# Moving one split item per chunk from GpSimd to VectorE, with new start and end code, in a CIN and MLP tower kernel

**Trace summary.** One profiled execution on the slowest core, in us unless ns is written; L12 is line 12 of the kernel. 1 busy time (PEld: TensorE's weight loads), 2 busy tenths in 40 slices (PEclk: granted clock), 3 DMA queues, 4 the chain that ended last, 5 costly groups with the idle time before them and its releaser, 6 DMA issues. The chain is left out here.

```text
span 2488.0 us, 35325 instructions
## 1 busy us (share of the span) xinstructions
PE 2374.3 (95%) x8296; PEld 1533.2 (62%) x8296; DVE 2218.6 (89%) x2071; ACT 1407.8 (57%) x1571; POOL 2141.6 (86%) x1332
## 2 busy tenths in 40 slices
PE   0699999999999999999999999999999999999999
PEld 0366666666666666666666666666666666666655
DVE  0599999999999999999999999999999999999971
ACT  1265555656555565655556555565655556565554
POOL 6589999899998999999998999999999999976660
PEclk9999999999999999999999999999999999999999
DMA  2777667766766776677677667667666676666620
GB/s 64 196 205 205 194 192 211 194 185 205 204 189 188 208 204 193 198 204 200 189 209 195 191 196 204 203 187 212 206 187 190 207 201 193 203 202 196 196 88 0
DMA packets 166678, 466.05 MB, mean 187 GB/s; under 512 B 53470, under 2 KB 67934, under 8 KB 158947
## 3 DMA queue, kind: packets, MB, share of 16 engines
q1 hardware_dynamic: 133592, 348.37, 50.6%
q10 hardware_dynamic: 13020, 111.62, 11.6%
q0 software_dynamic: 19968, 5.15, 2.6%
HBM read 455.13 MB, written 9.84 MB: 187 GB/s over the span
## 5 line engine op out<-in xcount | busy, mean ns | idle before, releaser
L333 POOL TENSOR_TENSOR lo<-prod,hi 128x1024 fp32r<-128x1024 f32 x576 | 1383.6, 2404 | 135.2 <-ACT hi L698 70.5
L598 DVE TENSOR_TENSOR prod<-x0rep,maps 128x1024 f32<-128x1024 f32 x896 | 1064.1, 1215 | 25.8 <-DMA x0rep<-x0rows 19.1
L801 PE MATMUL ps_z<-prod,w_sb 128*128 128x512 f32 (+1 forms) x2176 | 1011.3, 594 | 15.4 <-DVE prod L578 15.4
L698 ACT ACTIVATE hi<-prod 128x1024 fp32r<-128x1024 f32 x576 | 610.3, 1060 | 458.3 <-DVE prod L598 434.7
L843 PE MATMUL ps_z<-hi,w_lo 128*128 128x512 f32 x1792 | 764.5, 427 | 4.8 <-ACT hi L698 3.4
L817 PE MATMUL ps_z<-lo,w_hi 128*128 128x512 f32 x1792 | 696.4, 470 | 30.0 <-POOL lo L333 28.6
L469 POOL DMA_INDIRECT emb<-tbl,ids_sb x624 | 601.0, 963 | 126.0 <-issue 102.3
L843 PE MATMUL ps_z<-hi,w_hi 128*128 128x512 f32 x1792 | 708.6, 395 | 0.0
L801 PEld LDWEIGHTS ps_z<-prod,w_sb 128*128 128x128 f32 (+1 forms) x2176 | 412.2, 190 | 366.7 <-issue 307.0
L598 DVE TENSOR_TENSOR ps_v<-x0rep,maps 128x1024 f32<-128x1024 f32 x384 | 470.6, 1226 | 87.9 <-issue 61.9
L698 ACT ACTIVATE hi<-ps_v 128x1024 fp32r<-128x1024 f32 x384 | 393.2, 1024 | 203.5 <-DVE ps_v L598 192.3
(11 more groups left out here) (60 smaller groups left out, 648.8 us busy)
## 6 DMA issues: line engine op xcount, KB each, us to landing
x0rep<-x0rows SPq DMA_DIRECT2D x640, 256.0 KB, 4.3
x0rep<-x0rows SPq DMA_DIRECT2D x1280, 128.0 KB, 4.4
x0rot<-x0rows ACTq DMA_DIRECT2D x62, 1638.0 KB
emb<-tbl,ids_sb POOLq DMA_INDIRECT x624
x0rows<-x0stack ACTq DMA_DIRECT2D x62, 78.0 KB
x0rows<-x0stack ACTq DMA_DIRECT2D x62, 42.0 KB
x0rep<-w_split SPq DMA_DIRECT2D x1, 1920.0 KB, 8.1
logits<-logit SPq DMA_DIRECT2D x15, 128.0 KB, 4.2
```

Source lines behind the costliest of these rows:

```text
L333: op(low, product, high.bitcast(F32), ALU.subtract).then_inc(done, 1)
L598: nc.vector.tensor_tensor(out, pair(parity, j), twice(maps), ALU.mult) \
L698: nc.scalar.activation(hi[:, split_slot(q, c, k, HIS), :, :], product_of(q, c, k), ACT.Copy).then_inc(s_hi, 1)
L801: last = nc.tensor.matmul(z[:, :], w[0:rows, tile, :], x[0:rows, i, :], start=first and i == 0, stop=final and i == len(tiles) - 1)
```

**Starting point.**

| what | us |
|---|---|
| median of the runs | 2489.52 |
| the profiled execution's own time / its span | 2489.7 / 2488.0 |
| TensorE busy | 2374.3 (95%) |
| VectorE busy | 2218.6 (89%) |
| GpSimd busy | 2141.6 (86%) |
| ScalarE busy | 1407.8 (57%) |
| TensorE's low passes (L817) waiting for GpSimd's lo, total | 28.6 |
| VectorE idle ahead of its ps_v products (L598), total | 87.9 |
| TensorE waiting for the first spread (emb_rot), once | 60.5 |
| granted TensorE clock, mean | 0.999 |

**Reference program.**

```python
e = jnp.stack([tbl_f[ids[:, f]] for f in range(39)], axis=1)      # (2048, 39, 16)
x0 = xk = e
for idx, (W, b) in enumerate([(w0, b0), (w1, b1), (w2, b2)]):
    z = relu(jnp.einsum('bhd,bkd,hks->bsd', x0, xk, W) + b[None, :, None])
    if idx != 2:
        xk = z[:, :64, :]
        direct.append(z[:, 64:, :])
    else:
        direct.append(z)
z = jnp.sum(jnp.concatenate(direct, axis=1), axis=-1)             # (2048, 256)
h = jnp.concatenate([z, dense_ctx], axis=1)                       # (2048, 272)
h = jnp.maximum(h @ W_top1 + b_top1, 0.0)
h = jnp.maximum(h @ W_top2 + b_top2, 0.0)
y = h @ W_top3
```

**Patch.** One item of layer 1 changes from G to V, and the order of kinds and of the layer 2 tail items changes, so that VectorE has seven V items and GpSimd eight G items a chunk. A table says how many gathers follow each GpSimd item. The slots of products, hi and lo come from a Ring class, whose rounds may be one buffer short. At the start the spread is done by quarter of the fields as each has been gathered, the weights' lo is made after the last gather, and the first rotation load comes in three parts instead of two. At the end the dense columns and their weights lie in three bands of one 80-row operand (hi, lo and hi against hi, hi and lo), so that one fp32r matmul replaces the fp32 one; they are loaded one chunk earlier.

```diff
-TRANSPOSE_PLACE = 13
+TRANSPOSE_PLACE = 12
-RELU2_PLACE = 1
-MAPS1_PLACE = 5
-DIRECT0_PLACE = 5
-GATHER_PLACE = 3
-SUM_PLACE = 7
+RELU2_PLACE = 3
+MAPS1_PLACE = 4
+DIRECT0_PLACE = 6
+SUM_PLACE = 6
+GATHERS = ((2, 3, 1, 3, 0, 0, 1, 0), (1, 0, 1, 3, 1, 1, 1, 2), (0, 0, 0, 2, 2, 2, 1, 2), (2, 3, 0, 2, 0, 1, 0, 2))
+BANDS = (0, 32, 64)
+BANDED = 80
...
-KINDS1 = [V, G, WHOLE, G, V, G, WHOLE, G, V, WHOLE]
-KINDS2 = [V, G, WHOLE, G, V, WHOLE, G, G, V, G]
-MID = "TT0T000"
+KINDS1 = [V, WHOLE, G, WHOLE, V, G, V, WHOLE, G, V]
+KINDS2 = [V, G, G, WHOLE, V, G, WHOLE, G, V, G]
+MID = "T00TT00"
...
+class Ring:
+
+    def __init__(self, kinds, buffers):
+        self.kinds, self.turns = kinds, count(ITEMS, kinds) * Q
+        rounds = -(-self.turns // buffers)
+        short = rounds * buffers - self.turns
+        self.slots = [i for n in range(rounds)
+                      for i in range(buffers - ((n + 1) * short // rounds - n * short // rounds))]
+        assert len(self.slots) == self.turns and short <= rounds
+
+    def turn(self, q, c, k):
+
+        own = count(items_of(c)[:k], self.kinds)
+        if isinstance(c, int) and c < 0:
+            return own
+        return (before(c if isinstance(c, int) and c == 0 else Q + q, self.kinds) + own) % self.turns
+
+    def slot(self, q, c, k):
+        return self.slots[self.turn(q, c, k)]
+
+    def user_before(self, q, c, k):
+
+        turn, n = self.turn(q, c, k), 1
+        while self.slots[(turn - n) % self.turns] != self.slots[turn]:
+            n += 1
+        return back(c, k, n, self.kinds)
+
+
+PROD_RING = Ring(STORED, PRODS)
+HI_RING = Ring((V, G), HIS)
+LO_RING = Ring((V, G), LOS)
...
-            groups = ((0, 2, s_rot_start), (2, T0 - 2, s_rot)) if start else ((0, T0, s_rot),)
+            groups = ((0, T0, s_rot),)
+            if start:
+                groups = ((0, 2, s_rot_start), (2, 2, s_rot_next), (4, T0 - 4, s_rot))
...
             end = CHUNKS - 1
+            sp.wait_ge(s_prod, upto(end - 1, at(end - 1, 0, I0 - 1)))
+            sp.dma_start(dense_in, dense_t).then_inc(s_dense, 16)
+            sp.dma_start(wt1d_in, wt1d).then_inc(s_dense, 16)
+            sp.dma_start(wt2_sb, wt2.rearrange("(k p) m -> p k m", p=P)).then_inc(s_mlp_w, 16)
             sp.wait_ge(s_prod, upto(end, at(end, 2, I1 - 1)))
-            sp.dma_start(dense_sb, dense_t).then_inc(s_mlp_w, 16)
...
-                start, summed = GATHER_PLACE if q == 2 else 0, SUM_PLACE
+                counts = GATHERS[q] if len(mine) == len(GATHERS[q]) else (2,) * len(mine)
+                start, summed = [n > 0 for n in counts].index(True), SUM_PLACE
...
-                    if n >= start and fields:
-                        take = -(-len(fields) // (len(mine) - n))
-                        gather(i, fields[:take])
-                        fields = fields[take:]
+                    gather(i, fields[:counts[n]])
+                    fields = fields[counts[n]:]
...
             dve.wait_ge(s_whi, 1)
+            dve.wait_ge(s_gather[3], 16 * len(QUARTERS[3]))
             nc.vector.tensor_tensor(w_lo[:, :, :, :], stage, w_hi[:, :, :, :].bitcast(F32),
                                     ALU.subtract).then_inc(s_wlo, 1)
...
+            dve.wait_ge(s_dense_hi, 2)
+            low, last = slice(BANDS[1], BANDS[1] + DENSE), slice(BANDS[2], BANDS[2] + DENSE)
+            subtract(dense_st[low, :], dense_in[low, :], dense_st[low, :], s_dense_lo)
+            subtract(wt1d_st[last, :], wt1d_in[last, :], wt1d_st[last, :], s_dense_lo)
...
+            def spread_first():
+
+                for n, fields in enumerate(QUARTERS):
+                    first, end = fields[0], fields[-1] + 1
+                    act.wait_ge(s_gather[n], 16 * len(fields))
+                    for i in range(ROT):
+                        last = nc.scalar.activation(
+                            emb_rot[:, :, ROT * first + i:ROT * end:ROT].rearrange("p d f -> p f d"),
+                            emb[:, first:end, :], ACT.Copy)
+                        if n == len(QUARTERS) - 1:
+                            last.then_inc(s_spread, 1)
...
-            spread(0)
+            spread_first()
...
+            act.wait_ge(s_dense, 32)
+            act.wait_ge(s_used, upto(end, max(k for k, item in enumerate(items_of(end)) if item[2] != WHOLE
+                                              and HI_RING.slot(Q - 1, end, k) < 3)))
+            nc.scalar.activation(dense_st, dense_in, ACT.Copy).then_inc(s_dense_hi, 1)
+            nc.scalar.activation(wt1d_st, wt1d_in, ACT.Copy).then_inc(s_dense_hi, 1)
...
-                    nc.tensor.matmul(ps_h1[m], wt1d_sb[:, ms], dense_sb[:, cols], start=False, stop=True) \
+                    nc.tensor.matmul(ps_h1[m], wt1d_st[:, ms], dense_st[:, cols], start=False, stop=True) \
                         .then_inc(s_h1, 1)
```

More of the change, by code:

```diff
@@ L115 @@
 assert KINDS1[STACKED] != WHOLE and KINDS2[STACKED] != WHOLE
-assert Q % 2 == 0 and NP * Q % PRODS == 0 and NS * Q % HIS == 0 and NS * Q % LOS == 0 and len(TAIL) == 3
+assert Q % 2 == 0 and len(TAIL) == 3
 assert 2 * H1 <= len(SPLIT1) * 2 * S and M1 * H2 <= len(SPLIT2) * 2 * S
@@ L175, in rows_of, with dlrm_tower @@
     return (first, first + 1), (first + 2, first + 3)
-def dlrm_tower(nc, tables, ids, dense_t, ident, w0a, w0b, w1_whole, w2_whole, w_split, cin_bias, wt1, bt1,
+def dlrm_tower(nc, tables, ids, dense_t, ident, w0a, w0b, w1_whole, w2_whole, w_split, cin_bias, wt1, wt1d, bt1,
                wt2, bt2, wt3, x0rows, logits, out):
@@ L229, in dlrm_tower @@
         once = x0rep[:, I1 - TWICE:I1, :, :].rearrange("p a b n -> p (a b n)")
-        dense_sb = once[0:DENSE, 0:B]
-        wt1_sb = once[:, B:B + 2 * H1].rearrange("p (k m) -> p k m", k=2)
+        dense_in = x0rot[0:BANDED, 2:6, :].rearrange("p a n -> p (a n)")
+        wt1d_in = x0rot[0:BANDED, 6, :]
+        dense_st = hi[0:BANDED, 0:2, :, :].rearrange("p a b n -> p (a b n)")
+        wt1d_st = hi[0:BANDED, 2, 0, :]
+        wt1_sb = once[:, 0:2 * H1].rearrange("p (k m) -> p k m", k=2)
         wt2_sb = x0rot[:, 0:2, :].rearrange("p a n -> p (a n)").rearrange("p (k m) -> p k m", k=M1)
-        wt1d_sb = x0rot[0:DENSE, 2, 0:H1]
         all_logits = x0rep[:, 3:I1 - TWICE, :, :].rearrange("p a b n -> p (a b n)") \
@@ L242, in dlrm_tower @@
                         .rearrange("p (k m) -> p k m", k=M1) for w in (w_hi, w_lo))
-        logit_hi, logit_lo = hi[:, 0, :, :], lo[:, 0, :, :]
-        hidden_hi, hidden_lo = (x[:, 2:4, :, :].rearrange("p a b n -> p (a b) n") for x in (hi, lo))
+        logit_hi, logit_lo = hi[:, 3, :, :], lo[:, 0, :, :]
+        hidden_hi = hi[:, 4:6, :, :].rearrange("p a b n -> p (a b) n")
+        hidden_lo = lo[:, 2:4, :, :].rearrange("p a b n -> p (a b) n")
         ps_h1 = (ps_v[:, 0, :], ps_v[:, 1, :], maps1[:, :], maps2[:, :])
@@ L250, in dlrm_tower @@
         s_mlp_w = sem("s_mlp_w")
+        s_dense = sem("s_dense")
+        s_dense_hi = sem("s_dense_hi")
+        s_dense_lo = sem("s_dense_lo")
         s_spill = sem("s_spill")
@@ L254, in dlrm_tower @@
         s_rot_start = sem("s_rot_start")
+        s_rot_next = sem("s_rot_next")
         s_rot = sem("s_rot")
@@ L301, in wait_lo, with wait_split_free @@
             eng.wait_ge(s_lov if kind == V else s_log, upto(c, k, (kind,)))
-        def wait_split_free(eng, c, k, buffers):
-            past = back(c, k, buffers, (V, G))
+        def wait_split_free(eng, c, q, k, ring):
+            past = ring.user_before(q, c, k)
             if past:
                 eng.wait_ge(s_used, upto(*past))
[L309 to L318, removed]
         def product_of(q, c, k):
@@ L323, in product_of @@
                 return ps_v[:, :, :]
-            return prod[:, slot_of(q, c, k, STORED, PRODS), :, :]
+            return prod[:, PROD_RING.slot(q, c, k), :, :]
         def make_lo(eng, op, c, q, k, done):
             eng.wait_ge(s_hi, upto(c, k, (V, G)))
-            wait_split_free(eng, c, k, LOS)
-            low, high = lo[:, split_slot(q, c, k, LOS), :, :], hi[:, split_slot(q, c, k, HIS), :, :]
+            wait_split_free(eng, c, q, k, LO_RING)
+            low, high = lo[:, LO_RING.slot(q, c, k), :, :], hi[:, HI_RING.slot(q, c, k), :, :]
             product = product_of(q, c, k)
@@ L451, in _ @@
             end = CHUNKS - 1
+            sp.wait_ge(s_prod, upto(end - 1, at(end - 1, 0, I0 - 1)))
+            sp.dma_start(dense_in, dense_t).then_inc(s_dense, 16)
+            sp.dma_start(wt1d_in, wt1d).then_inc(s_dense, 16)
+            sp.dma_start(wt2_sb, wt2.rearrange("(k p) m -> p k m", p=P)).then_inc(s_mlp_w, 16)
             sp.wait_ge(s_prod, upto(end, at(end, 2, I1 - 1)))
-            sp.dma_start(dense_sb, dense_t).then_inc(s_mlp_w, 16)
-            sp.dma_start(wt1_sb, wt1[0:2 * P, :].rearrange("(k p) m -> p k m", p=P)).then_inc(s_mlp_w, 16)
-            sp.dma_start(wt1d_sb, wt1[2 * P:, :]).then_inc(s_mlp_w, 16)
-            sp.dma_start(wt2_sb, wt2.rearrange("(k p) m -> p k m", p=P)).then_inc(s_mlp_w, 16)
```

(36 more changed lines are left out.)

**Forecast.** The prediction took TensorE as almost full in the loop (2374 of 2488 us), with GpSimd and VectorE nearly full; gains of 6 (loop), 6.5 (head) and 12 (tail) summed to 24.5 us, giving 2465 us, 8 in 10 between 2448 and 2484.

**Outcome.** The kernel now needs 0.95% more time.

The changed kernel takes 2510.99 us (median of 4 runs, 2506.89 to 2512.21), against 2488.85 us before: a ratio of 1.0095, 95% interval 1.0079 to 1.011. It is slower by 22 us, where 24 us faster was forecast.

The account below looks back on a forecast made before the run.

Parts of the forecast that it names:

- The loop was to gain 6 us: Loop: GpSimd's waits shrink, VectorE has next to nothing in hand; net 6 us credited of TensorE's 28.6 us wait.
- Its first half: Loop: the change takes 2.4 us a chunk from GpSimd, so GpSimd's waits should shrink.
- Its second half: Loop: VectorE takes about 1.2 us a chunk more, just what its pause ahead of the ps_v products had spare.
- the strongest way to the other side: Loop: VectorE becomes the limit at 0.5 us a chunk, 31 us over 63 chunks, about 2502 us; slower 0.08.
- The chance of 0.08 for slower: Whole kernel: the probability given to a slower result, beside 0.86 for faster and 0.06 for same.
- The start was to gain 6.5 us: Head: about 5 us net from w_lo behind the gathers and the early spread, 1.5 us from the split rotation load.
- The first term: Head: w_lo behind the gathers and quarters spread early, less the row store's wait for w_lo: net about 5 us.
- The second: Head: the split rotation load gains 1.5 us.
- The end was to gain 12 us: Tail, top layer: sixteen dense parts become single passes, 13 us, less about 1 us for the new dense rounding.
- the 18.5 forecast: Both ends: the head's 6.5 us and the tail's 12 us of gain.

**Why the prediction was wrong.**

The change made the kernel 22 us slower for two reasons, both in the loop, against 16 us that the new ends gained. The gather table puts a tile's last gathers so late that ScalarE's spread waits for them (22 us), and the extra lo fills VectorE (14 to 16 us). With the last ten gathers of a tile issued earlier and nothing else changed, the kernel took 2488.9 us instead of 2511.0; with most of one lo taken from VectorE as well, 2472.7; with the loop of before and the new ends, 2473.4.

- The loop was to gain 6 us, since GpSimd's waits would shrink and VectorE had just enough to spare. This is the step that failed: the loop lost 37.6 us (2511.0 us for the changed kernel, 2473.4 for the loop of before with the new ends). Its first half: GpSimd's eight items instead of nine brought nothing, since TensorE's wait for GpSimd's lo stayed (28.6 us before, 27.7 after); even with both causes of the loss taken away, the new loop was no faster than the old one (2472.7 against 2473.4 us). GpSimd was then waiting itself, 176.7 us for ScalarE's hi instead of 70.5: what lacked was its input. Its second half: VectorE had 1.2 us of pause a chunk ahead of its ps_v products, and the lo costs about as much, but not all of a pause can be used. After the change it was busy 96.6% of the loop, and 97.4% once the gathers were early; the rest were short waits at other places. So the lo cost 16.3 us over 64 chunks, 0.25 us in each, or 13.5 us while the gathers were late.
- The gather table has no term in the prediction, and it cost more than VectorE's lo. Its second row puts three of ten gathers behind the last two GpSimd items, two of them behind the last one, just ahead of the chunk in which ScalarE spreads that tile. The spread waited 21.9 us for gathers in 14 tiles, where only the first tile had mattered before (1.1 us in the 1360 us from 500 to 1860, 14.4 after). The hi of the next items stands behind the spread on ScalarE, so each wait held it too, and VectorE stopped for it 14 times, 19.6 us in all; with the earlier gathers both waits are gone, and 22 us with them. GpSimd paused for 6.2 us in one tile, but a pause of 4.98 us is left with the earlier gathers, so only about 1.2 us of it is the wait's. How the wait passes from there to TensorE is not shown step by step: with VectorE's lo cut short the late gathers cost 24.8 us (2497.5 against 2472.7), so it is not only that VectorE was full.
- As the strongest way to the other side the prediction named VectorE becoming the limit, 31 us over 63 chunks, about 2502 us. The mechanism is real, and half as large: 13.5 us with the late gathers and 16.3 without. That 2511.0 lies near 2502 is luck, since more than half of the loss came from the gathers. By itself it would have eaten just what the ends gave: with early gathers the kernel is level with the one before (ratio 0.9996, 0.9981 to 1.0012). The chance of 0.08 for slower gave this too little weight, with VectorE at 94.7% and everything that it had spare given away.
- The start was to gain 6.5 us, 5 from the order of gathers, w_lo and spread and 1.5 from the split rotation load. It gained 4.9 us at the first product of layer 1. The first term was right: the store of the rows began at 57.81 us instead of 62.38, 4.6 us earlier and, as forecast, right behind w_lo. The second was too large: layer 0 did end earlier, but the first product of layer 1 then waited 7.28 us for its replicated rows. w_lo had stretched a gather from 0.95 to 4.64 us, and did the same to another, by then harmless, one after it was moved (3.66 us). The Trainium skill, GPSIMD Engine Reference, § Key points, says that GpSimd shares its SBUF interfaces with VectorE and contends with VectorE instructions that have two SBUF inputs; w_lo has two, and both traces agree.
- The end was to gain 12 us, and gained 13.9. Sixteen dense passes fell from 1.05 to 0.24 us and the passes behind them from 0.43 to 0.23, which the forecast had left out; the MLP became 15.7 us shorter, and the dense rounding cost 1.7 us of waiting ahead of it where 1 was guessed. Measured as time, both ends together gave 16 us of the 18.5 forecast.
- A suspicion after the result, that the new places of relu2 and the lane sums were the cause, was wrong as well: with the places of before in the new order the kernel took 2542.2 us, 31 us more, though at a granted clock of 0.985 instead of 0.995 to 0.997.

**What to carry to other kernels.**

Moving work off a nearly full engine pays only if the engine that takes it has room, and a pause once a chunk is not all room: count what the engine's other short waits take of that room first. When a change retimes transfers (here a table of gathers), follow each to the first instruction that waits for it, and ask what stands behind that instruction on its engine, since a wait of 1.6 us on one engine here held up what stood behind it, and so the engines that it feeds. And add up the ends and the loop separately: here the ends gave nearly what was expected, and the loop hid it.

**What the runs showed that was not expected.**

- The last gather before a spread was issued by 1053.68 us, and the spread that waited for it began at 1059.69, 6.0 us later. Over the whole trace a gather took 2.2 to 10.1 us from issue to landing, 3.3 in the median. Why these took longer is open.
- The two causes add up within the noise: 22.1 us for the gathers and 16.3 for the lo make 38.4, and the loop's whole loss is 37.6. Each of these is a difference of two times with intervals of 4 to 8 us to either side, so that they come so close is luck in part; from the ratios to the kernel before they are 24.6, 18.7 and 38.6. With the late gathers still in place the lo alone was worth 13.5.
- A wait's name can mislead: the row of GpSimd's 6.2 us names TensorE, but the item started 0.16 us after the end of ScalarE's hi, as in the run with early gathers, where such rows name the hi (0.17 us after one that ended at 1196.05, with 4.98 us idle ahead). In that run GpSimd's waits put down to TensorE fall from 24.2 to 2.2 us (1000 to 1580 us), and those for hi rise from 16.1 to 38.7: GpSimd still pauses behind the spread, and its idle time as a whole did not fall (44.7 us against 44.2), though the kernel became 22 us faster: GpSimd's pause was not what cost the time.
